# Recommendation tower on one core: fewer, longer stretches of dot products, a second bank for layers, three more picked lookups, and a new order of the last tiles

## The diff under test

`RUNS` goes from 8 to 4, so a stretch of dots is 64 matmuls instead of 32. The tenth picked table is picked in units 1 to 7 and gathered in unit 0 alone. Turned rows have one bank instead of two (in the last two tiles a pick bank serves as the second), layers and turned pairs have two instead of one, used in turn. A layer's matmul in the second and third layer waits only for the part of its input that it reads. Tile 0's rows are turned after unit 0's picks, between picks of unit 1, instead of in the midst of unit 0's picks. The order in the loop over tiles and in the last two tiles is new, on TensorE and, to match, on ScalarE, whose reordered copies are mostly left out below.

```diff
 
-LAST_IN = (1, 3, 5, 7)
+LAST_IN = range(1, UNITS)
...
 RAW = 4
-TURN_EARLY = 6
 
 SLOTS = 10
-SKIPPED = 7
-
-RUNS = 8
+SKIPPED = 5
+
+RUNS = 4
 RUN = HALF * 2 // RUNS
-SLOTS_BEFORE_LAST_RUN = 5
+SLOTS_BEFORE_LAST_RUN = 6
 
 
...
+def results_in(n):
+
+    u = n // 2 - 1
+    if n % 2:
+        return [(u, 2), (u, 3)] * (u >= 0) + [("pairs", n - 1)] + [(u, 4), (u, 5)] * (u >= 0)
+    return [(u - 1, 6)] * (u >= 1) + [("pairs", n - 1)] * (n < TILES - 2) + [(u, 0), (u, 1)] * (n < TILES - 2)
+
+
+RESULTS = [result for n in range(1, TILES - 1) for result in results_in(n)]
 
...
+        turned = pb("turned")
         dots = pb("dots", 2)
         pick = [pb(f"pick{k}") for k in range(2)]
-        layer = pb("layer")
+        layer = [pb(f"layer{k}") for k in range(2)]
 
         numbers = pb("numbers")
...
+        def turned_bank(n, j):
+
+            return pick[1] if n >= TILES - 2 and (NB * (n - TILES + 2) + j) % 2 else turned
+
         def layer_place(trip, m):
 
             t0, t1 = TRIPS[trip]
-            bank = layer if trip < ROTATING else [layer, pick[0], pick[1]][(MLP * (trip - ROTATING) + m) % 3]
+            bank = (layer[RESULTS.index((trip, m)) % 2] if trip < ROTATING
+                    else [layer[0], layer[1], pick[0]][(MLP * (trip - ROTATING) + m) % 3])
             return bank, (t1 - t0) * TILE
 
-        def results_before(n):
-
-            return max(0, MLP * ((n + 1) // 2 - 1) + (H1C if n % 2 == 0 else 0))
-
         def pairs_bank(n):
 
-            return layer if n < TILES - 3 else numbers
+            return layer[RESULTS.index(("pairs", n)) % 2] if n < TILES - 3 else numbers
 
         all_tables = tables | {PICKED[-1]: picked_tables[-1].rearrange("p (c d) -> (p c) d", d=DIM)}
 
...
@@ -378,79 +389,79 @@
                 if k + 2 < NP:
                     split_high(k + 2)
                 copy_picks(BUNCHES)
-                if k == TURN_EARLY:
-                    for j in range(NB):
-                        copy_turned(0, j)
             act.wait_ge(weights_loaded, 16 * (PARTS + 4))
-            place_picked(0, 0)
-            place_picked(0, 1)
-            for slot in range(SLOTS):
-                copy_picks(bunches_in(0)[slot])
...
             def turn_rows(n, j):
                 pe.wait_ge(gathered[n % 2][j], 16 * gathers_until(n, j))
-                if NB * n + j >= 2:
+                if turned_bank(n, j) is pick[1]:
+                    pe.wait_ge(pick_copied, len(PICKS))
+                if n >= TILES - 2 and NB * n + j - 1 > NB * (TILES - 2):
                     pe.wait_ge(turned_copied, NB * n + j - 1)
+                elif NB * n + j >= 1:
+                    pe.wait_ge(turned_copied, min(NB * n + j, NB * (TILES - 2)))
                 for c in range(bank_of(n, j)[1]):
-                    op = nc.tensor.transpose(turned[(NB * n + j) % 2][:, c * TILE:(c + 1) * TILE],
+                    op = nc.tensor.transpose(turned_bank(n, j)[:, c * TILE:(c + 1) * TILE],
...
+            def wait_bank(result):
+
+                e = RESULTS.index(result)
+                if e >= 2:
+                    kind, at = RESULTS[e - 2]
+                    if kind == "pairs":
+                        pe.wait_ge(zT_copied, at + 1)
+                    else:
+                        pe.wait_ge(layer_copied, MLP * kind + at + 1)
...
                 if trip < ROTATING:
-                    if result > 0:
-                        pe.wait_ge(layer_copied, result)
-                    if m == H1C:
-                        pe.wait_ge(zT_copied, t1 + 1)
+                    wait_bank((trip, m))
                 else:
-                    before = 0 if m < H1C else H1C if m < H1C + H2C else H1C + H2C
-                    pe.wait_ge(layer_copied, max(MLP * trip + before if before else 0, result - 2, MLP * ROTATING))
+                    pe.wait_ge(layer_copied, max(result - 2, MLP * ROTATING))
                     if result == MLP * ROTATING:
                         pe.wait_ge(pick_copied, len(PICKS))
                 cols = zT_columns(trip)
@@ -591,102 +612,93 @@
                 else:
                     terms = [(w3s[:, c:c + 1], h2[:, c, 0:n]) for c in range(H2C)]
                 to = bank[0:128 if m < MLP - 1 else 1, 0:n]
+
+                before = 0 if m < H1C + H2C else H1C
                 for i, (w, x) in enumerate(terms):
+                    if m >= H1C:
+                        pe.wait_ge(layer_copied, MLP * trip + before + i + 1)
                     op = nc.tensor.matmul(to, w, x, start=i == 0, stop=i == len(terms) - 1)
                 op.then_inc(layer_filled, 1)
 
             pe.wait_ge(ident_loaded, 16)
             for k in range(FIRST_PICK[1]):
                 picks(BUNCHES)
-                if k == TURN_EARLY:
-                    for j in range(NB):
-                        turn_rows(0, j)
             pe.wait_ge(weights_loaded, 16 * (PARTS + 4))
-            for slot in range(SLOTS):
-                picks(bunches_in(0)[slot])
+            for j in range(NB):
+                turn_rows(0, j)
+                picks(bunches_in(0)[2 * j])
+                picks(bunches_in(0)[2 * j + 1])
             for n in range(1, TILES - 2):
                 u, b = n // 2 - 1, bunches_in(n)
+                dot_products(n - 1, 0)
                 turn_rows(n, 0)
-                dot_products(n - 1, 0)
                 picks(b[0])
+                picks(b[1])
                 dot_products(n - 1, 1)
-                picks(b[1])
-                dot_products(n - 1, 2)
+                turn_rows(n, 1)
                 if u >= 0 and n % 2:
                     dense_layer(u, 2)
-                turn_rows(n, 1)
-                dot_products(n - 1, 3)
-                picks(b[2])
-                dot_products(n - 1, 4)
-                picks(b[3])
-                dot_products(n - 1, 5)
-                turn_rows(n, 2)
-                dot_products(n - 1, 6)
-                picks(b[4])
-                dot_products(n - 1, 7)
-                turn_rows(n, 3)
-                picks(b[5])
-                if u >= 0 and n % 2:
                     dense_layer(u, 3)
                 elif u >= 1:
                     dense_layer(u - 1, 6)
+                picks(b[2])
+                picks(b[3])
+                dot_products(n - 1, 2)
+                turn_rows(n, 2)
+                picks(b[4])
+                picks(b[5])
+                dot_products(n - 1, 3)
+                turn_rows(n, 3)
                 picks(b[6])
                 picks(b[7])
+                picks(b[8])
                 turn_pairs(n - 1)
-                picks(b[8])
-                if u >= 0:
-                    dense_layer(u, 4 if n % 2 else 0)
                 turn_rows(n, 4)
                 picks(b[9])
                 if u >= 0:
+                    dense_layer(u, 4 if n % 2 else 0)
                     dense_layer(u, 5 if n % 2 else 1)
             n, u = TILES - 2, ROTATING
+            dot_products(n - 1, 0)
             turn_rows(n, 0)
-            dot_products(n - 1, 0)
             dot_products(n - 1, 1)
+            turn_rows(n, 1)
+            dot_products(n - 1, 2)
+            turn_rows(n, 2)
+            dot_products(n - 1, 3)
             dense_layer(u - 1, 6)
-            dot_products(n - 1, 2)
-            dot_products(n - 1, 3)
-            turn_rows(n, 1)
-            dot_products(n - 1, 4)
-            dot_products(n - 1, 5)
-            turn_rows(n, 2)
-            dot_products(n - 1, 6)
-            dot_products(n - 1, 7)
             turn_rows(n, 3)
             turn_rows(n, 4)
+            dot_products(n, 0)
             turn_pairs(n - 1)
+            dot_products(n, 1)
             dense_layer(u, 0)
-            dot_products(n, 0)
-            dot_products(n, 1)
+            dot_products(n, 2)
             dense_layer(u, 1)
-            dot_products(n, 2)
             dot_products(n, 3)
+            turn_rows(n + 1, 0)
             dense_layer(u, 2)
-            dot_products(n, 4)
-            dot_products(n, 5)
             dense_layer(u, 3)
-            dot_products(n, 6)
-            dot_products(n, 7)
-            turn_rows(n + 1, 0)
+            turn_pairs(n)
+            turn_rows(n + 1, 1)
             dense_layer(u, 4)
             dense_layer(u, 5)
-            turn_rows(n + 1, 1)
-            turn_pairs(n)
+            turn_rows(n + 1, 2)
             dense_layer(u, 6)
-            for m in range(H1C):
-                dense_layer(WHOLE, m)
-            turn_rows(n + 1, 2)
+            dense_layer(WHOLE, 0)
             turn_rows(n + 1, 3)
-            dense_layer(WHOLE, H1C)
-            dense_layer(WHOLE, H1C + 1)
             turn_rows(n + 1, 4)
-            for run in range(RUNS // 2):
-                dot_products(n + 1, run)
-            dense_layer(WHOLE, H1C + 2)
-            for run in range(RUNS // 2, RUNS):
-                dot_products(n + 1, run)
+            dense_layer(WHOLE, 1)
+            dot_products(n + 1, 0)
+            dense_layer(WHOLE, 2)
```

(72 more changed lines are left out.)

## What the kernel has to compute

```python
e = jnp.stack([tbl_0[ids[:, 0]], ..., tbl_26[ids[:, 26]]], axis=1)   # 2048 x 27 x 128
dot = jnp.einsum('bnd,bmd->bnm', e, e)
z = dot.reshape(2048, 27 * 27)[:, [i * 27 + j for j in range(1, 27) for i in range(j)]]
h = jnp.concatenate([z, dense_ctx], axis=1)        # 2048 x 367
h = jnp.maximum(h @ W_top1 + b_top1, 0.0)          # 512
h = jnp.maximum(h @ W_top2 + b_top2, 0.0)          # 256
y = h @ W_top3                                     # 2048 x 1
```

## Where the time went without the edit

| what | before |
|---|---|
| time, median of 3 executions | 383.66 us (380.88 to 384.28) |
| the profiled execution's own time / its span | 381.36 us / 379.6 us |
| TensorE busy | 344.2 us (91%) |
| GpSimd busy | 267.4 us (70%) |
| VectorE busy / ScalarE busy | 224.1 us (59%) / 170.8 us (45%) |
| TensorE busy and granted clock, 118 to 159 us | 41.0 of 41 us, 1.00 |
| the same, 323 to 343 us | 15.3 of 20 us, 0.83 |
| the same, 355 to 365 us | 8.1 of 10 us, 1.00 |
| the same, 365 to 380 us | 8.4 of 15 us, 0.76 |
| start of the first and of the last gather | 3.2 us, 354.5 us |
| the last tile's third and fourth banks of rows are turned from | 357.7 us |
| TensorE idle among the last tile's dots, from 363.8 us | 1.55 us |

### Profiler output for the unedited kernel

How to read it: one execution, slowest core, us unless ns; L and a number is a source line. 1 busy time by engine, 2 the same in 40 slices (tenths; PEclk the granted TensorE clock), 3 DMA queues, 4 the chain that set the end, 5 groups by cost and what they waited for, 6 DMA issues and landing times.

```text
span 379.6 us, 13453 instructions
## 1 busy us (share of the span) xinstructions
PE 344.2 (91%) x6084; PEld 301.2 (79%) x6084; DVE 224.1 (59%) x195; ACT 170.8 (45%) x295; POOL 267.4 (70%) x284
## 2 busy tenths in 40 slices
PE   0766799999999999999999999999999999959947
PEld 0765688988888889888888889888888889738836
DVE  4799897966575848575565848475556756011010
ACT  3334424554543545364535445363544444624622
POOL 5777777777777777777777777777777777777300
PEclk9999999999999999999999999999999999969978
DMA  7987744333332353324332353325332332221100
GB/s 180 291 261 265 172 107 106 87 101 91 79 86 71 70 112 83 85 66 112 82 85 73 74 107 82 84 66 111 86 78 73 81 85 58 52 57 52 36 4 0
DMA packets 25453, 36.51 MB, mean 96 GB/s; under 512 B 8731, under 2 KB 19236, under 8 KB 25397
## 3 DMA queue, kind: packets, MB, share of 16 engines
q0 software_dynamic: 8960, 18.37, 19.4%
q1 hardware_dynamic: 15860, 16.13, 16.8%
q10 hardware_dynamic: 576, 1.16, 1.0%
HBM read 35.63 MB, written 0.01 MB: 94 GB/s over the span
## 4 chain that ended last, share of the span: by engine, by line
PE 86%; issue 4%; ACT 3%; DVE 2%; DMA 2%; POOL 2%; DVEq 0%; SPq 0%; ACTq 0%
PE pick L533 24%; PE pick L534 19%; PE layer L595 17%; PE dots L550 11%; PE turned L513 9%; PE pick L595 4%; POOL rows L225 2%; ACT packed L348 2%; PE layer L565 2%; DMA ids_of<-in_picked_ids 1%; DVE onehot L469 1%; DMA rows<-in_tbl,index 1%; PE numbers L565 1%; ACT pickedT L326 1%; DVE lo L478 1%
## 5 line engine op out<-in xcount | busy, mean ns | idle before, releaser
L225 POOL DMA_INDIRECT rows<-in_tbl,index x272 | 259.6, 954 | 85.4 <-issue 81.1
L469 DVE TENSOR_TENSOR onehot<-ids_of,numbers 128x1024 fp32r<-128x1024 int32 (+1 forms) x152 | 188.7, 1257 | 99.6 <-PE pick L534 94.7
L533 PE MATMUL pick<-onehot,hi 128*128 128x256 f32 x632 | 172.1, 306 | 20.0 <-DVE lo L478 10.7
L534 PE MATMUL pick<-onehot,lo 128*128 128x256 f32 x632 | 158.7, 285 | 0.0
L533 PEld LDWEIGHTS pick<-onehot,hi 128*128 128x128 f32 x632 | 121.7, 193 | 27.7 <-issue 10.0
L534 PEld LDWEIGHTS pick<-onehot,lo 128*128 128x128 f32 x632 | 122.3, 193 | 0.2
L326 ACT COPY pickedT<-pick 128x256 f32<-128x256 f32 x76 | 28.4, 374 | 77.4 <-PE pick L534 77.4
L313 ACT COPY eT<-turned 128x512 f32<-128x512 f32 (+2 forms) x80 | 49.4, 622 | 26.0 <-PE turned L513 25.1
L550 PEld LDWEIGHTS dots<-eT 128*27 128x27 f32 x4096 | 41.3, 105 | 21.3 <-issue 11.0
L550 PE MATMUL dots<-eT 128*27 128x27 f32 x4096 | 54.2, 191 | 2.8 <-issue 2.1
L513 PE MATMUL turned<-ident,rows 128*128 128x128 f32 x280 | 45.6, 281 | 3.8 <-DMA rows<-in_tbl,index 3.1
(11 more groups left out here) (30 smaller groups left out, 104.0 us busy)
## 6 DMA issues: line engine op xcount, KB each, us to landing
ids_of<-in_picked_ids SPq DMA_DIRECT2D x76, 128.0 KB
rows<-in_tbl,index POOLq DMA_INDIRECT x272
eT<-in_picked SPq DMA_DIRECT2D x4, 512.0 KB, 6.9
pickedT<-in_picked SPq DMA_DIRECT2D x2, 640.0 KB, 4.0
pickedT<-in_picked ACTq DMA_DIRECT2D x2, 512.0 KB, 5.8
pickedT<-in_picked SPq DMA_DIRECT2D x2, 512.0 KB, 7.4
w1s<-in_w SPq DMA_DIRECT2D x1, 768.0 KB
w2s<-in_w SPq DMA_DIRECT2D x1, 512.0 KB
```

What stands on the lines that cost most here:

```text
L225: pool.indirect_dma_start(rows[:, n % 2, a, :], None, all_tables[f], bass.IndirectOffsetOnAxis(ap=index[:, n, f:f + 1].bitcast(U32), axis= ...
L469: nc.vector.tensor_tensor(onehot[:, i % RING, 0:n, :], ids_of[:, at % ID_SLOTS, :].unsqueeze(1).to_broadcast([128, n, UNIT]), numbers[:, c ...
L533: nc.tensor.matmul(bank[:, 0:UNIT], hi[:, part], onehot[:, i % RING, c, :], start=first, stop=False)
L534: op = nc.tensor.matmul(bank[:, 0:UNIT], lo[:, part], onehot[:, i % RING, c, :], start=False, stop=last)
```

## Timing with the edit

Run time went down by 3.5%.

The kernel after takes 368.27 us (median of 4, 367.72 to 368.79) against 382.95 us (median of 4, 380.88 to 384.28): a ratio of 0.965, 95% interval 0.962 to 0.969 (383.66 us was the median of the first three executions of the kernel before). The profiled executions span 379.6 us before and 367.0 us after, 12.6 us less; the medians lie 14.7 us apart, as the profiled execution before was 1.6 us faster than its median and the one after 0.5 us slower.

What follows compares the result with a forecast made beforehand. TensorE was taken to bound the middle, with GpSimd's gathers nearly as full and holding TensorE up near the end. The span was to fall by 7.5 + 1.5 = 9 us, giving 374.5 us, range 368 to 381.5.

Steps and rivals of the forecast that it cites:

- the end: After the last row: 2 us of added layers, 1.5 us less idle, about 2 us less by higher clock; 1.5 us saved.
- Six gathers less: On GpSimd: 6 gathers dropped, 7.5 us, so the last row lands near 350 us instead of 357.5 us.
- Sixty picks more cost 6.3 us of TensorE: In the middle: 60 pick matmuls at 0.12 us add 7.2 us, less 6 transposes of about 0.15 us: +6.3 us.
- Fewer stretches save 4 us: In the middle: each merge saves 0 to 0.2 us, four a tile over thirteen tiles 0 to 10 us; 4 us taken.
- The way to a slower kernel: Merges save nothing, one row bank costs 0.7 us waits: middle 12 us later, about 389 us; slower by over 1%: 0.07.
- Where the loop ends: End of the middle: TensorE reaches the last two tiles at about 323 us again, as before.
- Turning tile 0 later saves 2 us: Before the loop: transposing tile 0 later, without its back-to-back copies, saves 2 us.

## Afterwards

### Why the prediction was right, and where its steps were off

The forecast was 374.5 us; the kernel takes 368.27 us, near the lower end of the range (368). The direction and the main mechanism held, but not every step: the sum had 7.5 us from an earlier last gather and 1.5 us from the end, 9 us in all, and the traces show 8.3 and 4.3 us, 12.6 us of span. The term that was mis-sized is the end.

**The main cause.** Two engines ran almost neck and neck: GpSimd, which issues a gather every 1.26 us and hardly pauses, and TensorE, busy through the whole loop. The change takes six gathers from GpSimd (its last one starts at 346.2 us instead of 354.5 us) and gives TensorE 60 more matmuls, which pays only because fewer stretches and a better order let TensorE be ready when the last row lands. The first half is shown by undoing the picks alone in the new kernel: the last gather starts at 354.5 us again, TensorE's waits for rows grow from 3.9 to 14.0 us, and the span from 367.0 to 376.3 us. The second half is shown by putting the picks alone into the old kernel: the last gather starts at 347.1 us, TensorE turns its row at 364.1 us, and the kernel takes 387.06 us, 1.6% more than before (ratio 1.016, 1.011 to 1.021). So the picks are worth 9.3 us of span in the new order and cost 4.6 us in the old. Of these 4.6 us, 3.6 us are three stalls in the loop that no wait explains (see the last section); without them the old order would lose about 1 us and still gain nothing from a gather that starts 7.4 us earlier.

**Six gathers less: right.** The prediction took 7.5 us; the last gather moved by 8.3 us.

**Sixty picks more cost 6.3 us of TensorE: about right.** Added alone to the kernel before, with the six transposes dropped, they raised TensorE's busy time in the loop from 267.1 to 272.7 us, 5.6 us. The loop itself grew by 7.3 us, but the rest of that is idle time, in the stalls just named.

**Fewer stretches save 4 us: too small.** A merge is two stretches of dots made one. The prediction read 0 to 0.2 us for each of 52 merges and took 0.08 us. Cutting the dots in eight again made the loop 8.9 us longer, 0.17 us a merge, and the span 5.3 us. The cost sits where picks are entered again (0.21 us each). A stretch of 64 takes 0.75 us in the mean, hardly more than two of 32 (0.70 us), where the prediction allowed for up to 0.9 us. The Trainium skill's page "TensorEngine Tiling (Array Packing)", section "Key Properties", says that changing the tiling mode drains TensorE; the dots run in tiles of 32 columns and the picks on the whole array, and the traces fit this: 0.21 us instead of 0.12 us from the last pick to the first dot, and 0.23 us instead of 0.12 us between the first two picks after dots. No run changed the tiling alone, so that it is the drain which costs this is not shown.

**What the rest of the loop's new order gives: not in the sum, and little of it is shown.** With the picks added to the kernel before, the loop takes 276.3 us; with the dots of the kernel after cut in eight, 272.0 us. These two differ mainly in the layers run in pairs, the two banks for them, the one for rows, and the places of all these between the dots. But 3.6 of the 4.3 us are the unexplained stalls of the first; TensorE's busy time differs by 0.7 us only (272.7 against 272.0 us), and layers take 0.6 us more in the second. What the new order did remove from the loop of the kernel before is 1.8 us of waits for packed pairs. Its pieces were not run apart.

**The way to a slower kernel: not taken.** The prediction had the single bank for rows make TensorE wait about 0.7 us at each bank. TensorE's idle time in the whole loop after is 0.1 us. The 12 us named for this way do not follow from its terms either: 0.7 us at each of five banks in thirteen tiles would be 45 us.

**Where the loop ends: misread.** The prediction let the loop end at 323 us and TensorE arrive there again. The loop before ended at 325.9 us, after its last layer, and ends at 318.4 us after: TensorE arrives 7.5 us earlier, not at the same time. That is why the waits for rows did not mostly vanish, as the prediction had it: they were 3.1 us before and are 3.9 us after.

**Turning tile 0 later saves 2 us: not borne out.** The pair of traces shows 1.6 us (the loop starts at 56.9 us before and 55.3 us after). But the three other kernels with the late turning start it at 57.8, 57.1 and 56.5 us, and the other one with the early turning starts it at 56.4 us: the start varies by more than the step is worth.

**The end: right in kind, but 4.3 us and not 1.5 us.** The prediction gave 1.5 us to the new order of the last tiles and the higher clock. From the start of the last gather to the end of the span it took 25.1 us before (379.6 - 354.5) and takes 20.8 us after (367.0 - 346.2). Some 3.1 us of the 4.3 us come from being ready: the last row was turned 5.7 us after its gather started, and is turned 2.6 us after it now. The prediction let its work begin at the landing before, and so missed this. The other 1.2 us lie behind that row, 19.4 us before and 18.2 us after, although 342 matmuls are recorded there instead of 310: the wait for the last tile's packed pairs fell from 2.54 to 0.53 us, and the mean granted clock rose from 0.82 to 0.93.

That the order does this is shown by putting the old order back in the last two tiles of the new kernel: the span was 374.2 us, 7.2 us more. Of this 1.2 us lie ahead of those tiles, 5.0 us between the loop's end and the last row's turning (35.4 against 30.4 us), and 1.0 us behind it. TensorE idles 3.5 us around the next-to-last tile's last rows and pairs (1.8 us in the kernel after) and then runs layers at half clock, 2.93 us where 1.53 us is enough; it also does more layers ahead of the last row. At the end it waits 2.50 us for packed pairs and runs at half clock once more.

The three effects, undone one at a time, cost 9.3, 5.3 and 7.2 us, 21.8 us in all, where the change brought 12.6 us. They don't add up: what one is worth depends on the others. For the picks this was measured (9.3 us gained with the others made, 4.6 us lost without them); for the other two it was not.

### What to carry to other kernels

When two engines finish close together, moving work from one to the other pays only as far as the receiver has room: here the same move cost 1.6% before the receiver had been relieved and brought 2.5% after (ratios to the kernel before of 0.991 without it and 0.965 with it). Make that room first, and look at both engines' last arrival (the last gather's start, the moment its row is used) rather than at busy shares. Where two kinds of matmul alternate, compare the start-to-start gaps at the seams: some 0.2 us a seam is invisible as idle time and was 8.9 us in sum here. Near the end, put ready work in front of whatever waits for a round trip through other engines, since here TensorE's idle stretches were followed by layers at half clock (2.93 us instead of 1.53 us).

### What the hardware showed that was not expected

Among the dots and layers of the last tile TensorE stands still for 0.65 to 1.8 us with no wait that the profile shows: 1.55 us before, 0.65 us after, 1.23 us with the picks undone, 0.91 us with eight stretches, 1.80 us with the picks alone, 1.74 us with the old order of the last tiles. In five of the six kernels another such gap, of 0.5 to 1.25 us, lies among the dots shortly after the loop. The loops have none, but for the old kernel with the picks added, which has three of them among its dots (0.79, 1.09 and 1.72 us): together 14 stalls in six traces, from the start of the loop on.

```profile
354.42 0.82 PE L620 MATMUL layer<-zT,w1s 128*128 128x128 f32 x5 [0.65 <-issue]
```

The traces point to the loading of instructions. The page of each kernel lists a queue for it, in the kernel after this one (packets, MB, share of the DMA engines):

```profile
q8 instruction: 48, 0.79, 0.9%
```

In the trace these are 48 transfers of 16 KB (49 in two of the kernels), one for every 255 to 261 recorded instructions of TensorE, and one every 7 us or so. Each of the 14 stalls ends 2.2 to 2.8 us after such a transfer began; the stall of 0.65 us shown above, for one, ends at 354.42 us, and the transfer began at 352.05 us. Most such transfers pass without a stall, so something else must come to it, perhaps how fast TensorE goes through its instructions there: 258 of them started in the 1.7 us between that transfer's start and the stall. No run changed how instructions are loaded; this cause is likely, not shown.

The gathers keep their time to three thousandths of a us: 1.257 to 1.260 us from one to the next, as a mean over 343 to 351 us, whatever TensorE did. That makes their last start a number to rely on when two kernels are compared.
